# A gated attention stage: sums two heads ahead, mixing in column tiles over up to five PSUM banks, the sign total in f16, the output bias added early

**Trace summary.** How to read it: one execution, slowest core, us unless ns; L and a number is a source line. 1 busy time by engine, 2 the same in 40 slices (tenths; PEclk the granted TensorE clock), 3 DMA queues, 4 the chain that set the end, 5 groups by cost and what they waited for, 6 DMA issues and landing times. The chain is left out here.

```text
span 3095.7 us, 42949 instructions
## 1 busy us (share of the span) xinstructions
PE 2856.2 (92%) x17929; PEld 1526.9 (49%) x17929; DVE 1622.5 (52%) x1939; ACT 1042.4 (34%) x1625; POOL 246.2 (8%) x333
## 2 busy tenths in 40 slices
PE   6999999998989999989999999999999996857899
PEld 3334443443434444456665666666666663425453
DVE  5358999994655666633434343434343432456310
ACT  2254343332433444333323232323333320453210
POOL 1000000000000655400000000000000000100000
PEclk9999999999999999999999999999999998878899
DMA  5033343334324444355555555556565542100203
GB/s 201 26 121 96 89 131 114 89 96 153 130 88 136 143 126 127 112 137 119 144 118 145 116 149 115 149 118 148 120 149 115 115 88 67 56 27 1 109 15 135
DMA packets 487031, 342.73 MB, mean 111 GB/s; under 512 B 246868, under 2 KB 451989, under 8 KB 482616
## 3 DMA queue, kind: packets, MB, share of 16 engines
q1 hardware_dynamic: 486840, 340.00, 40.3%
HBM read 230.80 MB, written 54.62 MB: 92 GB/s over the span
## 5 line engine op out<-in xcount | busy, mean ns | idle before, releaser
L1841 PE MATMUL ca_p_s<-early_halves,ca_qw 128*128 128x448 f16 (+2 forms) x1408 | 466.7, 331 | 1.4 <-DVE ca_qw L1964 1.4
L1842 PE MATMUL ca_p_s<-early_halves,ca_qw 128*128 128x448 f16 (+2 forms) x1408 | 466.8, 332 | 0.0
L1843 PE MATMUL ca_p_s<-early_halves,ca_qw 128*128 128x448 f16 (+2 forms) x1408 | 466.7, 331 | 0.0
L1964 DVE TENSOR_TENSOR ca_qw<-ca_p_w,ca_qw 128x512 f16<-128x512 f32 x128 | 88.4, 691 | 508.5 <-ACT ca_qw L1911 508.5
L394 PE MATMUL vw_pv<-vw_wv,vw_ctx 128*128 128x512 f16 (+1 forms) x688 | 263.7, 383 | 37.3 <-PEq L74 15.3
L396 PE MATMUL vw_pv<-vw_wv,vw_ctx 128*128 128x512 f16 (+1 forms) x688 | 263.2, 383 | 0.0
L395 PE MATMUL vw_pv<-vw_wv,vw_ctx 128*128 128x512 f16 (+1 forms) x688 | 263.1, 382 | 0.0
L1911 ACT ACTIVATE ca_qw<-ca_p_w 128x512 f16<-128x512 f32 x128 | 76.4, 597 | 504.4 <-PE ca_p_w L1822 504.4
L1843 PE MATMUL ca_p_s<-ca_ctx,ca_qw 128*128 128x448 f16 (+2 forms) x640 | 216.2, 338 | 0.0
L1842 PE MATMUL ca_p_s<-ca_ctx,ca_qw 128*128 128x448 f16 (+2 forms) x640 | 216.2, 338 | 0.0
L1841 PE MATMUL ca_p_s<-ca_ctx,ca_qw 128*128 128x448 f16 (+2 forms) x640 | 216.1, 338 | 0.0
(11 more groups left out here) (556 smaller groups left out, 5401.2 us busy)
## 6 DMA issues: line engine op xcount, KB each, us to landing
ca_stage<-in_ctx_t SPq DMA_DIRECT2D x97, 512.0 KB, 3.6
vd<-vw_vst SPq DMA_DIRECT2D x192, 256.0 KB, 2.3
ca_vals<-vd SPq DMA_DIRECT2D x64, 768.0 KB
vw_ring<-in_ctx_t SPq DMA_DIRECT2D x89, 512.0 KB, 3.9
ex_w_d<-in_w_d SPq DMA_DIRECT2D x8, 2048.0 KB, 7.9
vw_ring<-in_w_kv SPq DMA_DIRECT2D x16, 512.0 KB, 4.8
early_r<-state_rows SPq DMA_DIRECT2D x8, 1024.0 KB, 7.2
early_r<-in_w SPq DMA_DIRECT2D x2, 4096.0 KB, 12.4
```

What stands on the lines that cost most here:

```text
L1841: nc.tensor.matmul(o, a[:, 0, c, :], x[:, 0, c, lo:hi], start=(c == 0), stop=False)
L1842: nc.tensor.matmul(o, a[:, 0, c, :], x[:, 1, c, lo:hi], start=False, stop=False)
L1843: last = nc.tensor.matmul(o, a[:, 1, c, :], x[:, 0, c, lo:hi], start=False, stop=(c == CC - 1))
L1964: nc.vector.tensor_tensor(qw[f % 2][:, 1, c, :], p_w[:, :].rearrange("p (c n) -> p c n", n=P), qw[f % 2][:, 0, c, :], ALU.subtract).then_i ...
```

**Timings so far.**

- time, median of 3 runs: 3100.7 us (3096.34 to 3102.66)
- the profiled execution's own time: 3097.82 us
- its span: 3095.7 us
- TensorE busy in the span: 2856.2 us (92%)
- VectorE, ScalarE, GpSimd busy: 1622.5, 1042.4, 246.2 us
- mean granted TensorE clock: 0.966 of full speed
- gates, depths 2 and 3: about 2729 to 2784 us
- mixing, from the first `mix` to the last `add_out`: about 2815 to 2912 us

**Reference program.**

```python
q, k, v = jnp.split(query @ W_qkv.T + b_qkv, 3, axis=-1)     # then split into 8 heads of 64
qq, kq, vq = encode(q), encode(k), encode(v)                 # unit length, times exp(1j*phase)
def _entangle(state, gates):                                 # on qq and on kq
    for depth in range(3):
        s1, s2 = state[:, :, :-1], state[:, :, 1:]
        ctrl = jnp.abs(s1) ** 2
        rot = cos_t * s2 + sin_t * jnp.exp(1j * phi) * jnp.conj(s2)
        state = jnp.concatenate([ctrl * rot + (1.0 - ctrl) * s2, state[:, :, -1:]], axis=2)
    return state
for c in range(4):                                           # four "circuits"
    scores = jnp.abs(einsum('bsid,bsjd->bsij', conj(qa), ka)) ** 2 * SCALING
    w = jnp.sqrt(softmax(scores) + 1e-12)
    co = einsum('bsij,bsjd->bsid', w, vq) * coh              # mixing of the heads
    amp = jnp.clip(jnp.abs(co), 1e-6, 1.0)
    final += sup_w[c] * amp * jnp.exp(1j * angle(co))
measured = jnp.real(final).reshape(B, S, E)
return measured @ W_out.T + b_out                            # added to x
```

**Patch.**

- Gates: ScalarE runs the squares three items ahead of the factors (was two); VectorE sums the squares of the item after the next one (was the next). The value norms move a few items later.
- The scaled diagonals of the superposition weights move from ScalarE (8 pieces) to GpSimd (4 pieces, and two f16 halves of them, high and low). The zeroing of the padded value tile goes away.
- Mixing: a group's product was two accumulating f32 matmuls of 128x128 weights, half of them zero, over 256 columns each. It becomes two matmuls of 128x64 weights over 256 columns each, one into the upper and one into the lower 64 rows of PSUM. The results rotate over three, later five banks instead of two.
- `total`: the second set of four f32 matmuls (squared signs) becomes eight f16 matmuls; ScalarE scales its result in a new step (`rest`).
- `out`: the bias matmul goes; VectorE adds the bias to x before the gates. `out`, `faced` and `add_out` are placed somewhat later in their engines' orders, and `out` uses one bank.

```diff
             def mix(g):
                 u = g // 2
-                if g % 2 == 0 and u >= 2:
-                    pe.wait_ge(sign_done, 2 * u - 2)
+                before = [w for w in range(u) if MIX_BANKS[w] == MIX_BANKS[u]]
+                if g % 2 == 0 and before:
+                    pe.wait_ge(sign_done, 2 * (before[-1] + 1))
+                if g == 4:
+                    pe.wait_ge(picked_done, 16)
+                if g == 12:
+                    pe.wait_ge(wn_done, 2)
...
-                o = bank(4 + u % 2)[:, g % 2 * HN:(g % 2 + 1) * HN]
-                nc.tensor.matmul(o, vz[:, g, DH:3 * DH], wide[g % 4][:, 0:HN], start=True, stop=False)
-                nc.tensor.matmul(o, vz[:, g, 0:2 * DH], wide[g % 4][:, HN:2 * HN], start=False, stop=True).then_inc(x_ready, 1)
+                o = bank(MIX_BANKS[u])[:, g % 2 * HN:(g % 2 + 1) * HN]
+                for i in range(2):
+                    nc.tensor.matmul(o[i * DH:(i + 1) * DH, :], vz[:, g, :], wide[g % 4][:, i * HN:(i + 1) * HN], start=True,
+                                     stop=True).then_inc(x_ready, 1)
...
             def total(t):
-                for i, v in enumerate((clipped, unsigned)):
-                    parts = v[t % 2].rearrange("p (g c m t) -> p c m g t", c=CIRC, m=NH // 2, t=GT)
-                    for c in range(CIRC):
-                        last = nc.tensor.matmul(bank(6 + i), sup_d[:, i, c, :], parts[:, c, :, :, :], start=(c == 0),
-                                                stop=(c == CIRC - 1))
+                for c in range(CIRC):
+                    nc.tensor.matmul(bank(6), sup_d[:, c, :], by_circuit(clipped)[:, c, :, :, :], start=(c == 0),
+                                     stop=(c == CIRC - 1))
+                for c in range(CIRC):
+                    for l in range(2):
+                        last = nc.tensor.matmul(bank(7), sup_h[:, l, c, :], by_circuit(unsigned)[:, c, :, :, :],
+                                                start=(c + l == 0), stop=(c == CIRC - 1 and l == 1))
...
             def out(t):
                 for m in range(NH // 2):
-                    nc.tensor.matmul(bank(t % 2), y_t[:, t, m * P:(m + 1) * P], w_o[:, m, :], start=(m == 0), stop=False)
-                nc.tensor.matmul(bank(t % 2), k.ones[0:1, :], b_o[0:1, :], start=False, stop=True).then_inc(out_ready, 1)
+                    last = nc.tensor.matmul(bank(0), y_t[:, t, m * P:(m + 1) * P], w_o[:, m, :], start=(m == 0),
+                                            stop=(m == NH // 2 - 1))
+                last.then_inc(out_ready, 1)
...
-                if g % 8 == 5 and g >= 8:
+                if g % 8 == 7 and g >= 8:
                     out(g // 8 - 1)
...
         @block.scalar
-            LEAD = 2
+            LEAD = 3
...
-                if m == 2 * NU + 2:
-                    act.wait_ge(sup_ready, 1)
-                    act.wait_ge(r_ready, NH)
-                    for i in range(2):
-                        for c in range(CIRC):
-                            nc.scalar.activation(sup_d[:, i, c, :], k.ident[:, :], ACT.Copy,
-                                                 scale=sup[:, 2 + i, c:c + 1]).then_inc(diag_done, 1)
...
+            def rest(t):
+                act.wait_ge(t_ready, t + 1)
+                if t:
+                    act.wait_ge(y_ready, t)
+                nc.scalar.activation(none, bank(7), ACT.Identity, bias=eps[:, 1:2], scale=-1e-6).then_inc(none_done, 1)
...
         @block.vector
                 if m + 1 < len(items) and items[m + 1][0]:
                     turned(*items[m + 1])
-                    summed_squares(*items[m + 1])
+                if m + 2 < len(items) and items[m + 2][0]:
+                    summed_squares(*items[m + 2])
...
-                nc.vector.scalar_tensor_tensor(y_t[:, t, :], bank(7), eps[:, 1:2], y_1, ALU.add, ALU.add).then_inc(y_ready, 1)
+                dve.wait_ge(none_done, t + 1)
+                nc.vector.tensor_tensor(y_t[:, t, :], y_1, none, ALU.add).then_inc(y_ready, 1)
```

More of the change, by code:

```diff
@@ L2132, in head_attention @@
         w_v = wreg[:, DC * NH * P:].rearrange("p (c n) -> p c n", c=DC)
-        vz = wreg[:, :].rearrange("p (g n) -> p g n", g=NG)
-        w_o, b_o, b_v = st.sb("w_o", [P, NH // 2, D]), st.sb("b_o", [1, D]), st.sb("b_v", [1, D])
+        vz = wreg[:, 0:NG * DH].rearrange("p (g n) -> p g n", g=NG)
+        w_o, b_o, b_v = st.sb("w_o", [P, NH // 2, D]), st.sb("b_o", [P, D]), st.sb("b_v", [1, D])
         b_qk, rows, phase = st.sb("b_qk", [P, 2, NH]), st.sb("rows", [P, 2 * NM + 2 * CIRC]), st.sb("phase", [P, 2])
@@ L2171, in head_attention @@
         sel16 = spread[0:2 * NH, :].rearrange("p (i s d) -> p i s d", i=NH, s=2)
-        sup_d = spread[:, :].rearrange("p (i c n) -> p i c n", i=2, c=CIRC)
+        sup_d = spread[:, 0:CIRC * P].rearrange("p (c n) -> p c n", c=CIRC)
+        sup_h = spread[:, CIRC * P:2 * CIRC * P].bitcast(f16).rearrange("p (l c n) -> p l c n", l=2, c=CIRC)
         minus = r_re
@@ L2180, in head_attention @@
         clipped = [s_re_all[:, i, :] for i in range(2)]
-        unsigned = [s_im_all[:, i, :] for i in range(2)]
+        unsigned = [s_im_all[:, i, 0:NH * HN // 2].bitcast(f16) for i in range(2)]
+        none = s_im_all[:, 0, NH * HN // 2:NH * HN // 2 + BANK]
         y_t = f_all[:, 0, :].rearrange("p (t n) -> p t n", t=NT)
@@ L2206, in head_attention @@
             "ang_ready trig_done sup_max sup_exp sup_ready gates_ready diag_done")
-        v_ready, vsq_done, vl_ready, vl_root, vhat_done, vs_done, v_stored, vz_zero, vt_ready, vsign_done, face_done = \
-            st.sems("v_ready vsq_done vl_ready vl_root vhat_done vs_done v_stored vz_zero vt_ready vsign_done face_done")
+        v_ready, vsq_done, vl_ready, vl_root, vhat_done, vs_done, v_stored, vt_ready, vsign_done, face_done = \
+            st.sems("v_ready vsq_done vl_ready vl_root vhat_done vs_done v_stored vt_ready vsign_done face_done")
         vz_ready = [st.sem(f"vz_ready{a}") for a in range(2)]
@@ L2214, in head_attention @@
                                       "itot_ready ib_ready wn_done w_done")
-        wide_done, x_ready, sign_done, q_done, bounded, clip_done, t_ready, y_half, y_ready, out_ready, out_done = st.sems(
-            "wide_done x_ready sign_done q_done bounded clip_done t_ready y_half y_ready out_ready out_done")
+        wide_done, x_ready, sign_done, q_done, bounded, clip_done, t_ready, y_half, y_ready, out_ready, out_done, none_done, x_biased = st.sems(
+            "wide_done x_ready sign_done q_done bounded clip_done t_ready y_half y_ready out_ready out_done none_done x_biased")
         block = st.block()
+        MIX_BANKS = [4, 5, 1, 4, 5, 1] + [(2, 3, 4, 5, 1)[i % 5] for i in range(NG // 2 - 6)]
         score_bank = lambda m, a: (0, 4)[m % 2] + a
@@ L2234, in _ @@
             sp.dma_start(w_o[:, :, :], io.w_o).then_inc(ld_o, 16)
-            sp.dma_start(b_o[:, :], io.b_o).then_inc(ld_o, 16)
+            sp.dma_start(b_o[:, :], io.b_o[0].partition_broadcast(P)).then_inc(ld_o, 16)
             def store(a):
@@ L2243, in turn @@
                 sp.wait_ge(v_stored, 32 * (a + 1))
-                sp.wait_ge(vz_zero, 1)
+                sp.wait_ge(p_ready, 4 * NH)
                 for j in range(NH):
-                    sp.dma_start(vz[j * GT:(j + 1) * GT, a * HG:(a + 1) * HG, DH:2 * DH],
+                    sp.dma_start(vz[j * GT:(j + 1) * GT, a * HG:(a + 1) * HG, :],
                                  io.v_rows[a * HN:(a + 1) * HN, j * DH:(j + 1) * DH].rearrange("(g t) d -> t g d", t=GT))\
@@ L2271, in _ @@
                 g.tensor_scalar(turns_d[:, m, :], k.ident[:, :], tan[:, 0, m:m + 1], None, ALU.mult).then_inc(turns_made, 1)
-            g.wait_ge(p_ready, 4 * NH)
-            g.wait_ge(v_ready, NT)
-            g.memset(vz, 0.0).then_inc(vz_zero, 1)
+            g.wait_ge(sup_ready, 1)
+            g.wait_ge(r_ready, NH)
+            for c in range(CIRC):
+                g.tensor_scalar(sup_d[:, c, :], k.ident[:, :], sup[:, 2, c:c + 1], None, ALU.mult).then_inc(diag_done, 1)
+            g.wait_ge(diag_done, CIRC)
+            g.tensor_copy(sup_h[:, 0, :, :], sup_d).then_inc(diag_done, 1)
+            g.wait_ge(diag_done, CIRC + 1)
+            g.tensor_tensor(sup_h[:, 1, :, :], sup_d, sup_h[:, 0, :, :], ALU.subtract).then_inc(diag_done, 1)
         @block.tensor
@@ L2420, in total @@
                     pe.wait_ge(y_ready, t)
-                for i, v in enumerate((clipped, unsigned)):
-                    parts = v[t % 2].rearrange("p (g c m t) -> p c m g t", c=CIRC, m=NH // 2, t=GT)
-                    for c in range(CIRC):
-                        last = nc.tensor.matmul(bank(6 + i), sup_d[:, i, c, :], parts[:, c, :, :, :], start=(c == 0),
-                                                stop=(c == CIRC - 1))
+                by_circuit = lambda v: v[t % 2].rearrange("p (g c m t) -> p c m g t", c=CIRC, m=NH // 2, t=GT)
+                for c in range(CIRC):
```

(72 more changed lines are left out.)

**Effect.** New time over old: 0.9882, so faster.

The changed kernel took 3062.16 us (median of 4 runs, 3061.62 to 3065.92) against 3100.26 us before (median of 4, 3096.34 to 3102.66; the 3100.7 us above is the median of the first three): 38 us less, a ratio of 0.9882 with a 95% interval of 0.9867 to 0.9898. Its profiled execution took 3065.92 us, the longest of its four, with a span of 3063.9 us; before, it was 3097.82 and 3095.7 us.

A forecast was written before the change was run, and what follows sets the result against it. Two stretches, the gates' VectorE-ScalarE ring and the mixing's nearly full TensorE, were taken to bound the block, with nothing overlapping after it. Savings of 8 + 15 = 23 us gave 3077 us, with 3066 to 3089 holding it 8 times in 10.

The forecast's parts named there:

- The ring opens if the sum is early: Gates: with the sum made one item earlier, ScalarE's factors need no fresh sum, so VectorE and ScalarE stop waiting for each other.
- I put an item at 3.5 us: Gates: an item of depths 2 and 3 falls from 4.29 to 3.5 us, 9 us less over 12 to 14 items.
- 8 forecast: Gates: the total saving, 9 us over 12 to 14 items, less 1 us for friction.
- TensorE's rotation at the low clock, 3.4 us: Gates: once the ring opens, TensorE's rotation at 1.2 GHz takes 3.4 us an item, against about 2.6 us of VectorE.
- 20 us over three and a half tiles: Mixing: 5.9 us less a tile (3 column tiles, 1.8 f16 sign total, 1.1 bias), about 20 us in all.
- 5 us given back: Mixing: half-filled TensorE gets the low clock more often and VectorE waits at the totals, taking back 5 of 20 us.
- The unit prices: Mixing: column-tile passes cost 0.13 us each, the f16 sign total saves 1.8 of 3.60 us, the dropped bias 1.1 us.
- 14.8 us: Mixing: a tile of 128 tokens falls from 20.7 to 14.8 us, with about 12 us of VectorE work in it.
- The strongest other side: Mixing: TensorE stays at the low clock, a tile takes nearly 30 us, kernel about 3120 us; slower was given 0.02.

**Why the prediction was right in direction and too small.**

**Main cause of the measured outcome.** The kernel lost 38 us (3100.3 to 3062.2) because a ring of waits between VectorE and ScalarE in the gates opened (22 us, from the root of the lengths to the last product) and because the mixing got 15 us shorter (96.2 to 80.8). In the gates, VectorE's products had waited 24.8 us for ScalarE's factors and after the change waited 5.6 us, while VectorE's own work there stayed at 55 us. With the sum of squares moved one item ahead and nothing else, the kernel took 3085.0 us against 3099.6 before, and the gates 72.5 us instead of 87.9; with the whole change but the sum moved back, it took 3078.1 us and the gates 82.5.

**The ring opens if the sum is early: right.** An item is one head in one depth of the gates: squares, sum of squares, two factors, two products, a rotation. Each regular item had cost 4.29 us because VectorE's sum came after its products, ScalarE's two factors after the sum, and the next products after the factors. With the sum already made, ScalarE has its input before it needs it.

**The failed step: "I put an item at 3.5 us".** Forecast were 23 us in all, 38 came, and what is missing lies in the gates (8 forecast, 22 measured). The prediction priced the open ring by TensorE's rotation at the low clock, 3.4 us. Measured: 2.46 us, which is VectorE's four instructions of an item (starts 0.60, 0.60, 0.66 and 0.60 us apart). So a regular item saved 1.8 us and not 0.8: with the early sum alone the 13 items of depths 2 and 3 took 47.8 us instead of 63.1, 15 us less, where 8 were forecast. The 3.4 us never became the pace. From 2720 to 2740 us, where TensorE was busy 17.7 of 20 us (12.2 before in the same window), the granted clock was 1.00 (0.83 before). From 2740 to 2760 us it was 0.79 (0.74 before); around 2746 us some two rotations in a row ran at the low clock, and VectorE went on at 2.46 us without a wait. What a low clock that lasts would cost an item is not shown.

**A term that was missing.** The prediction counted only the regular items. The gates before also had items of 7.05, 6.62, 6.40 and 5.82 us, where the value steps sat between the gate steps. With the sum alone moved they stayed. With all but the sum changed, the first two fell to 4.28 us and the gates were 5.4 us shorter than before; with both, about 3 us more came than the two parts add up to. The last two hold VectorE's value norms, its own work, and stayed in the changed kernel (6.37 and 5.79 us). Forecast for the gates 8 us, measured 24 by the stretch itself and 22 with the later start of the factors. The longer lead of ScalarE has no visible part in it once the sum is early: with the lead back at two the kernel took 3065.8 us against 3103.3 before, the same ratio as the changed kernel's within its interval (0.9885 and 0.9882).

**The mixing: the sum came out, partly by luck.** Forecast were 20 us over three and a half tiles of 128 tokens, 5.9 us each, less 5 us given back, so 15; measured were 15.3. The 5 us had no working, so that they fit is luck. The unit prices held: a pass in column tiles 0.12 us (0.13 forecast), the f16 total 1.8 us, the bias product gone. The Trainium skill, TensorEngine Tiling (Array Packing), section "Key Properties", has it that tiles run independently and in parallel; the trace agrees, with 0.12 us a pass of 256 columns instead of 0.22. But a tile came out at 18.7 and 17.4 us instead of 14.8, so only 2.0 and 3.4 us of the 5.9 were cashed in; the rest of the 15 us came at the ends: 3.2 us before the first total (the sum over the four circuits, once a tile) and 6.8 us from the third total on. The column tiles alone are the smaller part: with the padded products back the mixing was 4.4 us longer, and still 10.9 us shorter than before.

**Why a tile is not 14.8 us.** The prediction took 5.9 us of work off a tile of 20.7 us, in which TensorE worked 18.8 and idled 1.9. The work came out as forecast, 12.9 us in a tile that had the full clock throughout. The give-back of 5 us was put on the low clock and on waits at the totals, and both are there: 6.5 us in the two full tiles, while the ends gave 1 us more than 5.9 us a tile would have. In the full tiles TensorE was busy 15.8 and 14.5 us, at granted clocks of 0.82 and 0.90, so the low clock costs 3.0 and 1.6 us, and it idled 2.86 us in each instead of 1.9, waiting for VectorE's output rows. The kernel with only the sum moved back has the same mixing program; its tile shows the same sum, 14.2 us busy at 0.90 and 2.86 us idle:

```profile
2848.68:2865.75 17.07, 14.21 (x59) 6.34 (x57) 10.99 (x19) 7.22 (x14) 0.00 (x0) 0.90 0.00 1
```

The full clock alone need not give the time back: with eight spread tiles and later clips a tile at the full clock took 17.1 us, with 4.2 us of idle TensorE. The wait itself comes from the chain from the totals through ScalarE's scaling and VectorE's output rows to the output product: 1.7 us before, 4.8 us now, because the change moved the output rows behind a clip, and the scaling behind signs, of a pair that is mixed only after the total. Moving the output product two groups later only moved the wait (to 3.56 us, ahead of a mix). No run put the output rows and the scaling earlier, so that this would free the tile is argued from the traces and not shown.

**The strongest other side** was that TensorE stays at the low clock through the mixing and a tile takes nearly 30 us. It did not: 0.84 granted on average over the mixing (0.94 before), and 18.7 us for the slowest full tile.

**What to carry to other kernels.**

When two engines wait for each other in a ring, price the open ring by the longest list of instructions that one of them has for an item (here 2.46 us), and take a third engine at its worst clock only for as long as it is seen there. Read the irregular items as well as the regular ones: moving one step opened the regular items, spreading the side work opened two of the four long ones (7.05 and 6.62 us), and the two that were VectorE's own work stayed. When an engine's work in a tile is cut by a third (18.8 to 12.9 us), look for the hand-over that becomes bare: here 2.0 and 3.4 us of the 5.9 were cashed in within a tile. And when steps are placed later to make room, ask what each then stands behind: the output rows, moved behind a clip, lengthened their hand-over from 1.7 to 4.8 us.

**What the runs showed of the hardware that was not expected.**

VectorE's products of 128x512 f32 take 0.68 us. Those that ran beside GpSimd's split of the diagonals into f16 took up to 1.64 us. Timeline of the changed kernel:

```profile
2708.02 0.69 DVE L2762 TENSOR_TENSOR ha_s_re<-ha_f_re,ha_n 128x512 f32<-128x512 f32 x1 [0.18 <-ACT ha_f_re L2522]
2708.07 4.28 POOL L2278 TENSOR_SCALAR ha_spread<-ident,ha_sup 128x128 f32<-128x128 f32 x4 [37.85 <-PE ha_ps L2315]
...
2712.42 0.61 POOL L2280 CAST ha_spread<-ha_spread 128x512 f16<-128x512 f32 x1
2712.68 0.89 DVE L2762 TENSOR_TENSOR ha_s_re<-ha_f_re,ha_n 128x512 f32<-128x512 f32 x1 [1.30 <-ACT ha_f_re L2522]
...
2713.12 1.47 POOL L2282 TENSOR_TENSOR ha_spread<-ha_spread 128x512 f16<-128x512 f32 x1
2713.50 1.64 DVE L2762 TENSOR_TENSOR ha_s_im<-ha_f_im,ha_n 128x512 f32<-128x512 f32 x1
```

The same pair of 0.89 (once 0.90) and 1.64 us stands beside the same two GpSimd instructions in the four other runs with a lead of three; with the lead at two it is one product of 1.56 us. The Trainium skill, GPSIMD Engine Reference, section "Specifications", has GpSimd share its SBUF interfaces with VectorE, with contention when VectorE's instruction has two SBUF inputs, as this product has; the trace agrees, with 1.64 us against 0.68. It goes both ways: the four scalings of 128x128 from 2708.07 us, merged in one row, took 1.63, 0.60, 1.51 and 0.60 us; the two long ones start 0.05 and 0.17 us after a pair of products began, and those products kept their 0.69 us. The slowed pair is 1.2 us longer than an undisturbed one; no run shows a cost in the kernel's time, since up to the first product of depth 2, which comes later, both traces take the same 34.7 us.
